# Early expert tiles in a decoder layer: a signal for each gather, their halves between the last sequence steps, and a shorter list

## The chip, the cores and the metric

The kernel runs on one core of one Trainium2 chip. The metric is the device time of one execution in microseconds.

## What is computed

A decoder layer on x of shape (16, 112, 256), in float32: 16 sequences of 112 tokens of width 256. Three sublayers follow each other, each added to its input and layer-normalized:

```
x = layernorm(x + S4D(x))            # W_in, causal conv of 4 taps, SiLU, long convolution by FFT, gate, W_out
x = layernorm(x + depool(x, ctx))    # RMS norms, W_in of 256x256, a decaying sum over the patches
logits = x @ Wr.T + br               # 8 experts
e = argmax(logits)                   # one expert for each token
x = layernorm(x + W2[e] @ relu(W1[e] @ x + b1[e]) + b2[e])    # 256 -> 1024 -> 256
```

## The kernel before

The kernel has three stages, in one program with a written order for each engine.

Stage A projects and convolves all 16 sequences. Stage B (`b_steps`, 20 steps s = 0 to 19) is a software pipeline over the sequences b: in step s the transform of b = s, its way back (`idft`) of s-1, the output projection (`project`) and first normalization of s-2, the second sublayer (`turn_x1`, `cross`) of s-3, and the router (`turn_x2`, `logit`) of s-4. TensorE turns (transposes) x1 and x2, ScalarE copies the turned tiles out of PSUM and applies the normalizations (L963, L965, `make_x2` at L1035), VectorE adds and measures, GpSimd computes the inverse roots (L730 to L745). The steps 16 to 19 are the emptying steps, in which no new sequence enters.

Stage C works on tiles of 128 tokens of one expert: tokens are ranked within their expert as their sequences come (`rank_token`, `rank_group`, `find_slot`), a list of tokens is made with a matmul of a place matrix (`in_place`) and token numbers (`parts`), rows are gathered from memory by GpSimd (`gather`), turned, multiplied with W1 (L1802) and W2 (L1821). The weights of all experts lie in SBUF by then; VectorE copies the W1 of each tile (`take_w1`, L1391).

Three tiles (EARLY = 3) are computed ahead of that loop, from the first 10 sequences alone (EARLY_SEQS). In step 15 `early_experts` computes which experts' full tiles these are and `early_tokens` which token goes where; in step 16 TensorE's `tokens_early` (L1698) and VectorE's `list_early` (L1242 to L1244) make the list `pick_e`, and GpSimd issues three gathers (`gather_early`, L752): number 0 ahead of the normalizations of sequences 14 and 13, numbers 1 and 2 behind them. SyncE loads the weights of tile 0 as soon as `expert_e` is set (L501, L506), those of tile 1 when all gathers have landed, and those of tile 2 when tile 0's have been used. A tile is turned (`turn_early`, L1667), moved by ScalarE (`move_early`, L943), multiplied with W1 in two halves (`hide_early(i, 0)` and `(i, 1)`, L1678), passed through ReLU in two halves (`relu_early`, L953), multiplied with W2 in two halves (`sum_up_early`, L1688) and added by VectorE (`sum_early`, L1250). All engines wait for `rows_e_loaded` at 48, that is for all three gathers.

TensorE's order in the steps 16 to 19 and behind them, before the change:

- step 16: idft(15), turn_x1(13), project(14), tokens_early, turn_x2(12), cross(13), logit(12)
- step 17: project(15), turn_x1(14), turn_x2(13), cross(14), logit(13), turn_early(0)
- step 18: turn_x1(15), cross(15), hide_early(0,0), turn_x2(14), hide_early(0,1), logit(14), rank_group
- step 19: turn_x2(15), sum_up_early(0,0), logit(15), sum_up_early(0,1)
- behind: rank_group of the last two sequences, turn_early(1), both halves of hide_early(1), the matmuls of the whole token list (L1774), both halves of sum_up_early(1), all of tile 2, then the loop over the other tiles (its first instruction is L1789).

ScalarE's: in step 17 last `move_early(0)`; in step 18 `relu_early(0, 0)` last; in step 19 `relu_early(0, 1)` ahead of the copy of x2; tile 1 behind the steps.

Of the kernel before, what the change touches and what calls it, by code (L numbers as in the profile page):

```python
# [30 lines left out]
P = 128  # L31
# [26 lines left out]
def constant_columns():  # L58
# [17 lines left out]
    put("iota", np.tile(np.arange(P), (P, 1)))  # L76
    put("early_no", np.tile(np.arange(EARLY) - FAR, (P, 1)))
    put("low_reset", np.tile((np.arange(LO) > 0).astype(float), (P, NB)))
# [35 lines left out]
def decoder_layer(nc, ins, out):  # L114
# [4 lines left out]
    with ExitStack() as ctx:  # L119
# [39 lines left out]
        logits = sb("logits", [L, NB * NE])  # L159
        early = sb("early", [P, EARLY * D + 96])  # L160

# [68 lines left out]
        def z_chunk(c):  # L230
# [43 lines left out]
        h_e, rows_t_e = two(FF), two(D)  # L274
        r = Region(early, EARLY * D + 96)
# [3 lines left out]
        token_ef, token_e, pick_e = r.cut(EARLY), r.cut(EARLY).bitcast(I32), r.cut(EARLY).bitcast(I32)  # L279
        e_bn = r.cut(6)  # L280
# [4 lines left out]
        by_expert = r.cut(EARLY_SEQS * NE, L).rearrange("p (b e) -> p b e", e=NE)  # L285
        tile_prev, tile_cap, is_early, early_in = (r.cut(EARLY_SEQS, L) for _ in range(4))
        in_tile_e = r.cut(EARLY_SEQS * EARLY, L).rearrange("p (b i) -> p b i", b=EARLY_SEQS)
# [73 lines left out]
        w1_e_loaded, w2_e_loaded = ([sem(f"{n}_loaded{q}") for q in range(2)] for n in ("w1_e", "w2_e"))  # L361
        expert_e_set, parts_e_set, token_e_ps, token_e_set, rows_e_loaded = (
            sem(s) for s in ("expert_e_set", "parts_e_set", "token_e_ps", "token_e_set", "rows_e_loaded"))
        rt_e_ps, rt_e_set, ht_e_ps, ht_e_set, f_e_ps, sum_e_set = (
# [94 lines left out]
        def _(sp):  # L459
# [48 lines left out]
            def step(pair, q):  # L508
# [13 lines left out]
                if 2 * pair + q == NB + 1:  # L522
                    sp.wait_ge(rows_e_loaded, 16 * EARLY)
                    load_early_w1(1)
                    load_early_w2(1)
# [44 lines left out]
        def _(pool):  # L570
# [179 lines left out]
            def gather_early(i):  # L750

                g.indirect_dma_start(rows_e[:, i, :], None, x2_early, bass.IndirectOffsetOnAxis(  # L752
                    ap=pick_e[:, i:i + 1], axis=0)).then_inc(rows_e_loaded, 16)

# [90 lines left out]
        def _(act):  # L845
# [111 lines left out]
            def step(pair, q):  # L957
# [40 lines left out]
                if (pair, q) == (1, 0):  # L998
                    a_gate(14)
                    for n in range(4, LA):  # L1000
                        a_plug(n)
                    a_gate(15)
                    act.wait_ge(k_sum, 2 * HT)
                    act.wait_ge(plug_set, LA)
                    a.activation(fall, plug, ACT.Relu, bias=const("m_part", L)).then_inc(fall_step, 1)
                    act.wait_ge(fall_step, 1)
                    a.activation(fall, fall, ACT.Exp, scale=-DECAY).then_inc(fall_step, 1)
                b, par, half = seq(pair, q, 3)
                if b is not None:
# [3 lines left out]
                if 2 * pair + q == NB + 2:  # L1013
                    make_x2(pair, q)
                if 2 * pair + q == NB + 3:
                    relu_early(0, 1)
# [5 lines left out]
                if 2 * pair + q == NB + 1:  # L1022
                    move_early(0)
                if 2 * pair + q == NB + 2:
                    relu_early(0, 0)

# [35 lines left out]

            move_early(1)
            relu_early(1, 0)
            act.wait_ge(in_tile_set, 1)
            a.activation(token_parts[:, :, 1, :], in_tile, ACT.Copy, scale=const("part", L)).then_inc(parts_set, 1)
            relu_early(1, 1)
            move_early(2)
# [7 lines left out]
        def _(dve):  # L1076
# [130 lines left out]
            def early_experts():  # L1207

                then_next(v.tensor_scalar(floor_e, total_e_ps, 1 / P, 0.5 / P - 0.5, ALU.mult, ALU.add))
                then_next(v.tensor_scalar(floor_e, floor_e, MAGIC, MAGIC, ALU.add, ALU.subtract))  # L1210
                then_next(v.tensor_tensor_scan(cap[:, 1:NE + 1], ones8, floor_e, 0.0, ALU.mult, ALU.add))
                then_next(v.tensor_scalar(cap[:, 1:NE + 1], cap[:, 1:NE + 1], float(EARLY), None, ALU.min))
                then_next(v.tensor_tensor(hits_e.rearrange("p (i e) -> p i e", e=NE),
                                          const("tile_no")[:, 0:EARLY * NE].rearrange("p (i e) -> p i e", e=NE),
                                          cap[:, 1:NE + 1].unsqueeze(1).to_broadcast([P, EARLY, NE]), ALU.is_ge))
                then_next(v.tensor_reduce(expert_f, hits_e.rearrange("p (i e) -> p i e", e=NE), AX_X, ALU.add))
                v.tensor_scalar(expert_e, expert_f, float(NE - 1), None, ALU.min).then_inc(expert_e_set, 1)
                then_next(v.tensor_tensor(d_e, cap[:, 1:NE + 1], cap[:, 0:NE], ALU.subtract))

            def early_tokens():  # L1220

                hot = one_hot[:, 0:EARLY_SEQS * NE].rearrange("p (b e) -> p b e", e=NE)
                within = tile_in[:, 0:EARLY_SEQS]
                wide = [L, EARLY_SEQS, EARLY]
# [12 lines left out]
                then_next(v.scalar_tensor_tensor(within, is_early, GONE, within, ALU.mult, ALU.add))  # L1237

# [7 lines left out]
            def sum_early(i):  # L1246

                dve.wait_ge(f_e_ps, i + 1)
                dve.wait_ge(rows_e_loaded, 16 * EARLY)
                v.tensor_tensor(rows_e[:, i, :], f_e[i], rows_e[:, i, :], ALU.add).then_inc(sum_e_set, 1)  # L1250
# [12 lines left out]
            def step(pair, q):  # L1263
# [62 lines left out]
                s = 2 * pair + q  # L1326
                if s + 1 in RANKED:
                    rank_token(RANKED.index(s + 1))
# [112 lines left out]
        def _(pe):  # L1441
# [260 lines left out]
            def step(pair, q):  # L1702
# [177 lines left out]
```

## Time and profile before

| | |
|---|---|
| median of 3 runs | 350.91 us (349.57 to 351.19) |
| the profiled execution | 349.82 us, span 347.9 us |
| TensorE matmul busy | 326.0 us (94%) |
| VectorE, ScalarE, GpSimd busy | 61%, 43%, 57% |
| mean granted TensorE clock | 0.975 of full |

The span is from the first to the last instruction of the profiled execution. All stretches of time below are microseconds from its start. A granted clock of 1.00 is 2.4 GHz, one of 0.50 is 1.2 GHz.

### The profile page before, as it was taken

The numbers are of one execution on the slowest core, as the hardware profiler recorded it, in microseconds if no ns is written. First come the engines' busy times: TensorE is split into PE (matmuls) and PEld (weight loads), VectorE is DVE, ScalarE is ACT, GpSimd is POOL, SyncE is SP. The second block draws the span as 40 slices with busy tenths as digits, with TensorE's granted clock in tenths as the row PEclk, the third lists the DMA queues.
The fourth block names the chain that finished last, engine by engine and source line by source line (L and its number), as shares of the span: only waits on it lengthen the run. The fifth ranks groups of instructions, "written<-read, shape, count | busy, mean of one in ns | idle before, by whom it ended". The sixth has DMA issues, their size and how long they took to land.

```text
span 347.9 us, 6577 instructions
## 1 busy us (share of the span) xinstructions
PE 326.0 (94%) x1923; PEld 256.0 (74%) x1924; DVE 213.7 (61%) x499; ACT 150.7 (43%) x383; POOL 199.8 (57%) x325
## 2 busy tenths in 40 slices
PE   7999989999999999999997899989999999999970
PEld 2555555566777788777785598889999999999950
DVE  6999995625977788788896246543344444344431
ACT  3888864246543444443454233333442234422320
POOL 4689990335587675786866412312764565565652
PEclk9999999999999999999999599999999999999995
DMA  7920002403467755665228689930210101101120
GB/s 176 359 56 2 2 0 62 160 0 106 126 187 222 204 172 160 187 209 174 84 86 296 217 289 390 346 163 2 75 48 22 41 30 27 34 29 34 30 49 22
DMA packets 19999, 42.43 MB, mean 122 GB/s; under 512 B 3761, under 2 KB 10905, under 8 KB 18554
## 3 DMA queue, kind: packets, MB, share of 16 engines
q1 hardware_dynamic: 17370, 37.32, 33.0%
q0 software_dynamic: 1872, 4.59, 4.5%
q8 instruction: 17, 0.28, 0.3%
q10 hardware_dynamic: 720, 0.08, 0.2%
q14 instruction: 20, 0.16, 0.1%
HBM read 37.16 MB, written 5.34 MB: 122 GB/s over the span
## 4 chain that ended last, share of the span: by engine, by line
PE 72%; DVE 11%; issue 5%; POOL 3%; DMA 3%; ACT 3%; SPq 0%; POOLq 0%; DVEq 0%; ACTq 0%
PE ps L1802 16%; PE ps L1821 14%; DVE stage_b L1123 8%; PE ps L1600 7%; PE ps L1622 7%; PE ps L1489 5%; PE ps L1538 4%; PE ps L1645 4%; PE ps L1539 4%; PE ps L1688 2%; PE ps L1649 2%; DMA w<-in_x_t 1%; PE ps L1678 1%; PE ps L1789 1%; PE ps L1657 1%
## 5 line engine op out<-in xcount | busy, mean ns | idle before, releaser
L1802 PEld LDWEIGHTS ps<-stage_b 128*128 128x128 f32 x480 | 55.8, 192 | 2.3 <-issue 1.6
L1802 PE MATMUL ps<-stage_b 128*128 128x128 f32 x480 | 56.2, 275 | 1.2 <-ACT stage_b L1060 1.2
L1821 PE MATMUL ps<-w,stage_b 128*128 x240 | 54.4, 380 | 0.9 <-DVE stage_b L1428 0.9
L1821 PEld LDWEIGHTS ps<-w,stage_b 128*128 128x128 f32 x240 | 44.5, 190 | 6.7 <-issue 1.3
L1271 DVE TENSOR_TENSOR stage_b<-ps,w 112x512 f32<-112x512 f32 x64 | 39.7, 682 | 13.4 <-PE ps L1539 11.3
L715 POOL TENSOR_TENSOR stage_b<-stage_b 112x512 f32<-112x512 f32 x16 | 21.3, 1334 | 37.9 <-DVE stage_b L1271 25.8
L1600 PEld LDWEIGHTS ps<-consts,stage_b 112*128 112x128 f32 x256 | 31.0, 192 | 7.3 <-issue 6.6
L1051 ACT ACTIVATE stage_b<-ps,b 128x128 f32<-128x128 f32 x120 | 32.6, 382 | 5.7 <-issue 5.7
L1060 ACT ACTIVATE stage_b<-ps 128x256 f32<-128x256 f32 x16 | 6.1, 383 | 64.4 <-PE ps L1789 64.4
L785 POOL DMA_INDIRECT stage_b<-x_rows,stage_b x18 | 28.3, 1571 | 6.8 <-issue 5.2
L1123 DVE SCALAR_TENSOR_TENSOR stage_b<-ps,w,stage_b 128x444 f32<-128x444 f32 (+2 forms) x48 | 31.1, 671 | 1.4 <-ACT stage_b L865 0.3
L1600 PE MATMUL ps<-consts,stage_b 112*128 112x112 f32 x256 | 31.1, 275 | 0.1
L1622 PE MATMUL ps<-w,stage_b 128*112 128x256 f32 x128 | 30.3, 380 | 0.0
L1391 DVE COPY stage_b<-w 128x2048 f32 x16 | 19.8, 1238 | 15.0 <-issue 11.3
L1452 PE MATMUL ps<-w 128*128 128x448 f32 x64 | 26.6, 543 | 1.2 <-DMA w<-in_x_t 1.2
L963 ACT ACTIVATE stage_b<-stage_b 112x256 f32<-112x256 f32 x16 | 9.6, 599 | 40.6 <-POOL stage_b L734 40.6
L1489 PE MATMUL ps<-w 128*128 128x448 f32 x64 | 26.7, 544 | 0.0
L1428 DVE TENSOR_TENSOR stage_b<-ps,shared 128x256 f32<-128x256 f32 x15 | 6.4, 425 | 29.6 <-PE ps L1821 28.9
L1622 PEld LDWEIGHTS ps<-w,stage_b 128*112 128x112 f32 x128 | 21.4, 177 | 3.8
L716 POOL TENSOR_TENSOR stage_b<-stage_b 112x512 f32<-112x512 f32 x16 | 20.6, 1288 | 0.0
L831 POOL DMA_INDIRECT out<-stage_b x15 | 15.8, 1051 | 8.4 <-POOL stage_b L828 8.1
L1162 DVE TENSOR_SCALAR stage_b<-stage_b 128x256 f32<-128x256 f32 x15 | 6.2, 413 | 21.4 <-POOL stage_b L826 21.4
(217 smaller groups left out, 601.1 us busy)
## 6 DMA issues: line engine op xcount, KB each, us to landing
w<-in_w SPq DMA_DIRECT2D x16, 512.0 KB, 4.6
w<-in_w SPq DMA_DIRECT2D x7, 1024.0 KB, 4.8
w<-in_w SPq DMA_DIRECT2D x16, 256.0 KB
stage_b<-in_ctx SPq DMA_DIRECT2D x16, 224.0 KB, 3.0
stage_b<-in_w SPq DMA_DIRECT2D x3, 1024.0 KB, 7.3
w<-in_x_t SPq DMA_DIRECT2D x4, 448.0 KB, 8.4
stage_b<-in_x SPq DMA_DIRECT2D x16, 112.0 KB, 3.2
x_rows<-stage_b SPq DMA_DIRECT2D x16, 112.0 KB
```

Of the source, the lines that this page charges most:

```text
L715: g.tensor_tensor(y_spec[:, 0, :], prod[:, 0, :], prod[:, 1, :], ALU.subtract)
L716: g.tensor_tensor(y_spec[:, 1, :], prod[:, 2, :], prod[:, 3, :], ALU.add).then_inc(y_set, 1)
L785: g.indirect_dma_start(rows[:, place, :], None, x2_rows, bass.IndirectOffsetOnAxis(ap=index, axis=0)).then_inc(rows_loaded[place], 16)
L1051: last = a.activation(h_t[:, par, m * P:(m + 1) * P], ps[:, 2 * par + m // 4, (m % 4) * P:(m % 4 + 1) * P], ACT.Relu, bias=b1[:, bass.ds(e ...
L1123: ins_ = v.scalar_tensor_tensor(acc[:, :, back:L], raw[:, :, 0:L - back], conv_w[:, h, tap:tap + 1], acc[:, :, back:L], ALU.mult, ALU.add)
L1271: last = v.tensor_tensor(prod[:, n, :], ps[0:L, x_part, :], spec[:, k_part, :], ALU.mult)
L1452: last_ = m.matmul(ps[:, h, 0:CW], w_in[:, k, h * P:(h + 1) * P], hid_t[:, k, bass.ds(c * CW, CW)], start=(k == 0), stop=(k == DT - 1))
L1489: last_ = m.matmul(ps[:, z_bank(unit), 0:CW], w_in[:, k, H + unit % HT * P:H + (unit % HT + 1) * P], hid_t[:, k, unit // HT * CW:(unit // ...
L1600: last_ = m.matmul(ps[:, 3, h * L:(h + 1) * L], y_spec[:, s, h * P:(h + 1) * P], const(name, L), start=(s == 0), stop=(s == 1))
L1622: last_ = m.matmul(ps[0:L, 4, 0:D], gated[:, par, h * L:(h + 1) * L], w_out[:, h, :], start=(h == 0), stop=(h == HT - 1))
L1802: last_ = m.matmul(ps[:, 2 * par + f // 4, (f % 4) * P:(f % 4 + 1) * P], w1_now[par][:, k, f * P:(f + 1) * P], rows_t[:, par, k * P:(k + 1 ...
L1821: last_ = m.matmul(ps[:, 4 + par, 0:D], h_t[:, par, f * P:(f + 1) * P], w2[:, e, f, :], start=(f == 0), stop=(f == FT - 1))
```

## The change

Each of the three gathers gets a semaphore of its own, and TensorE and VectorE wait for the one of their tile; SyncE still waits for all three. TensorE's order becomes:

- step 17: project(15), turn_x1(14), turn_x2(13), turn_early(0), cross(14), hide_early(0,0), logit(13)
- step 18: turn_x1(15), hide_early(0,1), cross(15), sum_up_early(0,0), turn_x2(14), sum_up_early(0,1), logit(14), rank_group
- step 19: turn_x2(15), turn_early(1), logit(15), hide_early(1,0)
- behind: rank_group, hide_early(1,1), both halves of sum_up_early(1), the matmuls of the token list, then tile 2 as before.

ScalarE's `relu_early(0, 0)` moves ahead of the copy of x1 (L1012) in step 18, `relu_early(0, 1)` behind `make_x2` of that step, and `move_early(1)` to the end of step 19. The list: instead of two sums over experts (the tile's number before and the cap) and five steps on them, the distance of each expert's first tile to each of the three tiles is computed in `early_experts` (`near_e`), and `early_tokens` has one multiply, one sum and one comparison; three steps go to `leave_out_early`, called in step 17.

```diff
@@ early_experts
-                then_next(v.tensor_tensor(d_e, cap[:, 1:NE + 1], cap[:, 0:NE], ALU.subtract))
+                then_next(v.tensor_tensor(near_e, numbers, cap[:, 0:NE].unsqueeze(1).to_broadcast(each), ALU.subtract))
+                then_next(v.scalar_tensor_tensor(near_e, hits, -FAR, near_e, ALU.mult, ALU.add))
@@ early_tokens
-                for o, per in ((tile_prev, cap[0:L, 0:NE]), (tile_cap, d_e[0:L])):
-                    then_next(v.tensor_tensor(by_expert, hot, per.unsqueeze(1).to_broadcast([L, EARLY_SEQS, NE]), ALU.mult))
-                    then_next(v.tensor_reduce(o, by_expert, AX_X, ALU.add))
-                then_next(v.tensor_tensor(is_early, tile_cap, within, ALU.is_gt))
-                then_next(v.tensor_tensor(early_in, tile_prev, within, ALU.add))
-                then_next(v.scalar_tensor_tensor(early_in, is_early, -FAR, early_in, ALU.mult, ALU.add))
-                then_next(v.tensor_tensor(in_tile_e, early_in.unsqueeze(2).to_broadcast(wide),
-                                          const("early_no", L).unsqueeze(1).to_broadcast(wide), ALU.is_equal))
+                then_next(v.tensor_tensor(by_expert, hot.unsqueeze(2).to_broadcast(all_e),
+                                          near_e[0:L].unsqueeze(1).to_broadcast(all_e), ALU.mult))
+                then_next(v.tensor_reduce(near_tile, by_expert, AX_X, ALU.add))
+                then_next(v.tensor_tensor(in_tile_e, near_tile, within.unsqueeze(2).to_broadcast(wide), ALU.is_equal))
...
-                then_next(v.scalar_tensor_tensor(within, is_early, GONE, within, ALU.mult, ALU.add))
+            def leave_out_early():
+
+                then_next(v.tensor_tensor(d_e, cap[:, 1:NE + 1], cap[:, 0:NE], ALU.subtract))
+                then_next(v.tensor_reduce(is_early, in_tile_e, AX_X, ALU.max))
+                then_next(v.scalar_tensor_tensor(tile_in[:, 0:EARLY_SEQS], is_early, GONE, tile_in[:, 0:EARLY_SEQS],
+                                                 ALU.mult, ALU.add))
@@ turn_early (and sum_early, with dve)
-                pe.wait_ge(rows_e_loaded, 16 * EARLY)
+                pe.wait_ge(rows_e_loaded[i], 16)
@@ TensorE's step
                     turn_x1(NB - 2)
                     turn_x2(NB - 3)
+                    turn_early(0)
                     cross(NB - 2)
+                    hide_early(0, 0)
                     logit(NB - 3)
-                    turn_early(0)
                 if s == NB + 2:
                     turn_x1(NB - 1)
+                    hide_early(0, 1)
                     cross(NB - 1)
-                    hide_early(0, 0)
+                    sum_up_early(0, 0)
                     turn_x2(NB - 2)
-                    hide_early(0, 1)
+                    sum_up_early(0, 1)
                     logit(NB - 2)
                     rank_group(RANKED.index(s))
                 if s == NB + 3:
                     turn_x2(NB - 1)
-                    sum_up_early(0, 0)
+                    turn_early(1)
                     logit(NB - 1)
-                    sum_up_early(0, 1)
+                    hide_early(1, 0)
@@ behind the steps
-            turn_early(1)
-            hide_early(1, 0)
             hide_early(1, 1)
+            sum_up_early(1, 0)
+            sum_up_early(1, 1)
 
             pe.wait_ge(parts_set, 2)
...
-            sum_up_early(1, 0)
-            sum_up_early(1, 1)
             turn_early(2)
```

## Rows read from the trace of the kernel before

**Rows 1.** The page: TensorE's granted clock in 40 slices, in tenths.

```profile
PEclk9999999999999999999999599999999999999995
```

**Rows 2.** Windows: length, busy us of PE, PEld, DVE, ACT, POOL; PEclk, DMA share, GB/s.

```profile
188.10:190.60 2.50, 0.82 (x4) 0.40 (x4) 1.04 (x4) 2.25 (x6) 2.16 (x5) 1.00 0.96 341
190.60:194.10 3.50, 3.39 (x10) 2.60 (x10) 0.61 (x2) 0.29 (x1) 2.18 (x5) 0.52 0.57 185
197.00:200.97 3.97, 3.97 (x13) 3.30 (x14) 0.97 (x3) 0.42 (x1) 0.00 (x0) 0.50 1.00 396
209.40:226.35 16.95, 15.86 (x123) 14.31 (x122) 10.02 (x33) 5.79 (x19) 5.51 (x6) 1.00 0.96 369
```

**Rows 3.** Timeline of TensorE: start, us, line, what, and in brackets the idle before it.

```profile
184.01 0.41 PE L1698 MATMUL ps<-w 112*128 112x6 bf16 x10 [0.52 <-DVE w L1234]
188.93 0.41 PE L1610 MATMUL ps<-consts,stage_b 112*128 112x112 f32 x2 [0.84 <-ACT stage_b L963]
190.61 1.96 PE L1645 MATMUL ps<-w_x,stage_b 128*112 128x256 f32 x4
194.26 0.69 PE L1667 MATMUL ps<-consts,early 128*128 128x128 f32 x2 [0.26 <-DMA early<-x_early,early]
195.91 0.63 PE L1610 MATMUL ps<-consts,stage_b 112*128 112x112 f32 x2 [0.96 <-ACT stage_b L963]
```

**Rows 4.** Timeline of GpSimd and ScalarE, then the chain's row of gather 2.

```profile
185.60 1.23 POOL L752 DMA_INDIRECT early<-x_early,early  x1 [1.46 <-DVE early L1244]
193.03 0.26 POOL L734 TENSOR_SCALAR stage_b<-stage_b 112x2 f32<-112x2 f32 x1
194.99 0.38 ACT L943 ACTIVATE stage_b<-ps 128x256 f32<-128x256 f32 x1 [4.09 <-PE ps L1667]
...
190.95 3.26 DMA early<-x_early,early
```

**Rows 5.** Timeline of VectorE.

```profile
181.44 0.17 DVE L1218 TENSOR_TENSOR early<-early 128x8 f32<-128x8 f32 x1
...
183.62 0.25 DVE L1233 TENSOR_SCALAR w<-w,consts 112x30 bf16<-112x30 f32 x1
...
183.87 0.16 DVE L1237 SCALAR_TENSOR_TENSOR stage_b<-w,stage_b 112x10 f32<-112x10 f32 x1
...
199.93 0.42 DVE L1315 TENSOR_TENSOR stage_b<-ps,stage_b 112x256 f32<-112x256 f32 x1 [4.20 <-PE ps L1649]
...
212.82 0.51 DVE L1367 TENSOR_TENSOR stage_b<-stage_b,consts 112x336 f32<-112x336 f32 x1
...
215.17 0.33 DVE L1376 TENSOR_TENSOR stage_b<-consts,stage_b 128x168 f32<-128x168 f32 x1
```

**Rows 6.** First weights; software queue's packets, MB (190.0 to 190.5, to 191.0); L785's landing.

```profile
182.59 0.38 SPq L501 DMA_DIRECT2D w<-in_w  x1
...
q0 software_dynamic: 6, 0.02, 11.9%
...
q0 software_dynamic: 28, 0.08, 40.6%
...
DMA to landing us min/median/max: 3.2/4.1/6.9
```

**Rows 7.** The chain that ended last: start, us, what.

```profile
177.69 0.86 PE ps L1645 x4
...
213.42 0.76 POOL stage_b L773
...
218.35 0.22 PE ps L1667 x2
218.57 0.52 issue
219.09 3.81 PE ps L1678 x32
222.90 3.46 PE ps L1688 x16
```

More of the change, by code:

```diff
@@ L76, in constant_columns @@
     put("iota", np.tile(np.arange(P), (P, 1)))
-    put("early_no", np.tile(np.arange(EARLY) - FAR, (P, 1)))
     put("low_reset", np.tile((np.arange(LO) > 0).astype(float), (P, NB)))
@@ L159, in decoder_layer @@
         logits = sb("logits", [L, NB * NE])
-        early = sb("early", [P, EARLY * D + 96])
+        early = sb("early", [P, EARLY * D + 112])
         w1_flat = sb("w1", [P, NE * DT * FF])
@@ L274, in decoder_layer @@
         h_e, rows_t_e = two(FF), two(D)
-        r = Region(early, EARLY * D + 96)
+        r = Region(early, EARLY * D + 112)
         rows_e = r.cut(EARLY * D).rearrange("p (i d) -> p i d", i=EARLY)
@@ L279, in decoder_layer @@
         token_ef, token_e, pick_e = r.cut(EARLY), r.cut(EARLY).bitcast(I32), r.cut(EARLY).bitcast(I32)
+        near_e = r.cut(EARLY * NE).rearrange("p (i e) -> p i e", e=NE)
         e_bn = r.cut(6)
@@ L284, in decoder_layer @@
         r = Region(w2_flat[:, at_:at_ + 512], 512)
-        by_expert = r.cut(EARLY_SEQS * NE, L).rearrange("p (b e) -> p b e", e=NE)
-        tile_prev, tile_cap, is_early, early_in = (r.cut(EARLY_SEQS, L) for _ in range(4))
+        by_expert = r.cut(EARLY_SEQS * EARLY * NE, L).rearrange("p (b i e) -> p b i e", i=EARLY, e=NE)
+        is_early = r.cut(EARLY_SEQS, L)
+        near_tile = r.cut(EARLY_SEQS * EARLY, L).rearrange("p (b i) -> p b i", b=EARLY_SEQS)
         in_tile_e = r.cut(EARLY_SEQS * EARLY, L).rearrange("p (b i) -> p b i", b=EARLY_SEQS)
@@ L361, in decoder_layer @@
         w1_e_loaded, w2_e_loaded = ([sem(f"{n}_loaded{q}") for q in range(2)] for n in ("w1_e", "w2_e"))
-        expert_e_set, parts_e_set, token_e_ps, token_e_set, rows_e_loaded = (
-            sem(s) for s in ("expert_e_set", "parts_e_set", "token_e_ps", "token_e_set", "rows_e_loaded"))
+        expert_e_set, parts_e_set, token_e_ps, token_e_set = (
+            sem(s) for s in ("expert_e_set", "parts_e_set", "token_e_ps", "token_e_set"))
+        rows_e_loaded = [sem(f"rows_e_loaded{i}") for i in range(EARLY)]
         rt_e_ps, rt_e_set, ht_e_ps, ht_e_set, f_e_ps, sum_e_set = (
@@ L522, in step @@
                 if 2 * pair + q == NB + 1:
-                    sp.wait_ge(rows_e_loaded, 16 * EARLY)
+                    for i in range(EARLY):
+                        sp.wait_ge(rows_e_loaded[i], 16)
                     load_early_w1(1)
@@ L752, in gather_early @@
                 g.indirect_dma_start(rows_e[:, i, :], None, x2_early, bass.IndirectOffsetOnAxis(
-                    ap=pick_e[:, i:i + 1], axis=0)).then_inc(rows_e_loaded, 16)
+                    ap=pick_e[:, i:i + 1], axis=0)).then_inc(rows_e_loaded[i], 16)
             counted_at = 0
@@ L1007, in step @@
                     a.activation(fall, fall, ACT.Exp, scale=-DECAY).then_inc(fall_step, 1)
+                if 2 * pair + q == NB + 2:
+                    relu_early(0, 0)
                 b, par, half = seq(pair, q, 3)
@@ L1014, in step @@
                     make_x2(pair, q)
-                if 2 * pair + q == NB + 3:
                     relu_early(0, 1)
@@ L1023, in step @@
                     move_early(0)
-                if 2 * pair + q == NB + 2:
-                    relu_early(0, 0)
+                if 2 * pair + q == NB + 3:
+                    move_early(1)
             def make_x2(pair, q):
@@ L1060, in move_rows @@
                 a.activation(rows_t[:, par, :], ps[:, 6, 0:D], ACT.Copy).then_inc(rt_set, 1)
-            move_early(1)
             relu_early(1, 0)
+            relu_early(1, 1)
             act.wait_ge(in_tile_set, 1)
             a.activation(token_parts[:, :, 1, :], in_tile, ACT.Copy, scale=const("part", L)).then_inc(parts_set, 1)
-            relu_early(1, 1)
             move_early(2)
@@ L1212, in early_experts @@
                 then_next(v.tensor_scalar(cap[:, 1:NE + 1], cap[:, 1:NE + 1], float(EARLY), None, ALU.min))
[L1213 to L1216, printed above, removed]
+                hits = hits_e.rearrange("p (i e) -> p i e", e=NE)
+                numbers = const("tile_no")[:, 0:EARLY * NE].rearrange("p (i e) -> p i e", e=NE)
+                each = [P, EARLY, NE]
+                then_next(v.tensor_tensor(hits, numbers, cap[:, 1:NE + 1].unsqueeze(1).to_broadcast(each), ALU.is_ge))
+                then_next(v.tensor_reduce(expert_f, hits, AX_X, ALU.add))
                 v.tensor_scalar(expert_e, expert_f, float(NE - 1), None, ALU.min).then_inc(expert_e_set, 1)
-                then_next(v.tensor_tensor(d_e, cap[:, 1:NE + 1], cap[:, 0:NE], ALU.subtract))
+                then_next(v.tensor_tensor(near_e, numbers, cap[:, 0:NE].unsqueeze(1).to_broadcast(each), ALU.subtract))
+                then_next(v.scalar_tensor_tensor(near_e, hits, -FAR, near_e, ALU.mult, ALU.add))
             def early_tokens():
@@ L1223, in early_tokens @@
                 within = tile_in[:, 0:EARLY_SEQS]
-                wide = [L, EARLY_SEQS, EARLY]
-                for o, per in ((tile_prev, cap[0:L, 0:NE]), (tile_cap, d_e[0:L])):
-                    then_next(v.tensor_tensor(by_expert, hot, per.unsqueeze(1).to_broadcast([L, EARLY_SEQS, NE]), ALU.mult))
-                    then_next(v.tensor_reduce(o, by_expert, AX_X, ALU.add))
-                then_next(v.tensor_tensor(is_early, tile_cap, within, ALU.is_gt))
-                then_next(v.tensor_tensor(early_in, tile_prev, within, ALU.add))
-                then_next(v.scalar_tensor_tensor(early_in, is_early, -FAR, early_in, ALU.mult, ALU.add))
-                then_next(v.tensor_tensor(in_tile_e, early_in.unsqueeze(2).to_broadcast(wide),
-                                          const("early_no", L).unsqueeze(1).to_broadcast(wide), ALU.is_equal))
+                wide, all_e = [L, EARLY_SEQS, EARLY], [L, EARLY_SEQS, EARLY, NE]
+                then_next(v.tensor_tensor(by_expert, hot.unsqueeze(2).to_broadcast(all_e),
+                                          near_e[0:L].unsqueeze(1).to_broadcast(all_e), ALU.mult))
+                then_next(v.tensor_reduce(near_tile, by_expert, AX_X, ALU.add))
+                then_next(v.tensor_tensor(in_tile_e, near_tile, within.unsqueeze(2).to_broadcast(wide), ALU.is_equal))
                 v.tensor_scalar(parts_e[:, :, 1, :], in_tile_e, const("part", L), None, ALU.mult).then_inc(parts_e_set, 1)
@@ L1248, in sum_early @@
                 dve.wait_ge(f_e_ps, i + 1)
-                dve.wait_ge(rows_e_loaded, 16 * EARLY)
+                dve.wait_ge(rows_e_loaded[i], 16)
                 v.tensor_tensor(rows_e[:, i, :], f_e[i], rows_e[:, i, :], ALU.add).then_inc(sum_e_set, 1)
@@ L1326, in step @@
                 s = 2 * pair + q
+                if s == NB + 1:
+                    leave_out_early()
                 if s + 1 in RANKED:
```

## The prediction

> **What bounds the kernel now.** I read the page first. TensorE is busy for 94% of the span (the table), and its granted clock drops in one slice before the end [rows 1]. The windows around that slice give four stretches [rows 2]. From 188.1 to 190.6 us TensorE has 0.82 us of work. Then it runs at half clock until 200.97, with another gap from 194.1 to 197.0. From 197.0 its matmuls are unbroken, and 3.97 us later the clock is back. From 209.4 to 226.35, where the tile loop begins, it is nearly full at full clock. So the end of the kernel moves with whatever starts TensorE earlier between 183 and 209 us; the later stretch has no gap worth more than 0.5 us, and from 226.35 the order is untouched.
>
> The timeline of TensorE names the gaps [rows 3]. 184.01: `tokens_early` sat 0.52 us for the list. 188.93 and 190.09: the turns of sequences 14 and 13 wait for ScalarE, which waits for GpSimd. 194.26: `turn_early(0)`. 195.91: `turn_x1(15)`, waiting for L963. The ScalarE and GpSimd rows, read in the timeline of the same stretch, tell why [rows 4]: GpSimd issues gather 0 at 185.60 and only then normalizes sequence 14; gathers 1 and 2 go out at 189.56 and 190.95; `turn_early(0)` needs all three; ScalarE stands at `move_early(0)` until 194.99 and holds up L963 of sequence 15, whose input was ready at 193.3 (L734: 193.03 and 0.26 long).
>
> **Part 1, the list.** Before, from L1218 to the first of the parts is 181.44 to 183.62, 2.18 us in nine steps, and L1237 (0.16) stands ahead of L1285 [rows 5]. After: two ops on 24 elements (0.19 and 0.20, between the 0.17 of 8 elements and the 0.33 of 168), one multiply and one sum over 240 elements, one comparison of 30 (0.19). For 240 the trace has 168 elements at 0.33 and 336 at 0.51 [rows 5]; between them 0.41. With 0.03 from each to the next: 0.22 + 0.23 + 0.44 + 0.44 + 0.22 = 1.55. The parts are ready 0.63 us earlier; TensorE ends `project(14)` at 183.49 and so gains the 0.5 it sat. VectorE, which reaches L1242 by its own work, also drops L1237: pick_e comes about 0.84 earlier and gather 0 goes out at 184.8. Bounds: 0.3 and 0.51 for a 240-element op move this by 0.2 either way.
> The three steps put into `leave_out_early` (0.17 + 0.19 + 0.16 and gaps, 0.6) run at step 17 before `rank_token`, where VectorE next has nothing for 4.2 us [rows 5]. Without that cover they would cost 0.6.
> GpSimd is 0.84 earlier everywhere: `turn_x1(14)` at 188.1, `turn_x2(13)` at 189.25 to 189.45.
>
> **Part 2, a signal for each gather, and `turn_early(0)` ahead of `cross(14)`.** What is late next is gather 0 itself. It was issued at 185.60, but the software queue's first 6 packets are seen between 190.0 and 190.5 and 28 more by 191.0, while the early weights (issued from 182.59 on) fill the engines until then [rows 6]. The three gathers together show 144 packets, so one is 48, and at 28 in half a microsecond the first landed near 191.2. Gather 2, on emptier engines, needed 3.26 [rows 4]. Issued 0.84 earlier it is still behind w2_e(0), whose issue hangs on expert_e, which doesn't move. I take the landing as 191.2; the bounds are 188.1 (184.8 + 3.3) and 191.7 (184.8 + 6.9, the longest of the other gathers [rows 6]). So TensorE waits at `turn_early(0)` from 189.45 to 191.2, and `cross(14)`, which began at 190.61, stands behind it: that is a new wait and costs 0.9 there. The clock will still fall, since 187.6 to 191.2 is emptier than the stretch that made it fall before.
> The Trainium skill, "DMA: Bandwidth & Descriptors", section "Queues, rings and completion order", says that each DMA engine takes turns between its queue rows packet by packet. By that rule gather 0 would not wait for all that was queued before it; the trace shows no packet of it for over 3 us after its instruction's end. What it would give is the first rival.
>
> **Part 3, the new order.** From 191.2 TensorE has work without a gap. `hide_early(0,0)` needs w1_e(0) (issued 182.59, lands in 4.8 to 7.2) and `move_early(0)`, which ends about 192.3, under `cross(14)`. `turn_x1(15)` needs L963: gather 1 and 2 at 188.7 and 190.1, L734 done near 192.5, L963 at 193.1; TensorE is not there before 195. `cross(15)` needs L1012, now behind `relu_early(0,0)` (1.14 and 0.6 of value load): covered by `hide_early(0,1)`, 1.9. If that cover were gone it would cost 1.7. `turn_x2(15)` needs `cross(15)` plus about 3.0 (the row at 199.93 to L745's end, then 0.6), covered by both `sum_up_early(0,·)` with turn, logit and ranks, 4.3. At the end, `rank_group(4)` to the last parts is 4.6 (209.6 to 214.2), now under `hide_early(1,1)` and both sums of tile 1, 1.9 + 3.46 = 5.4 [rows 7].
> Work from 191.2 to the loop at full clock, from the chain and timeline rows [rows 3, 7]: `turn_early` 0.22, `cross` 1.30, half hide 1.90, logit 0.32, turn 0.19, half hide 1.90, `cross` 1.30, sum 1.73, turn 0.19, sum 1.73, logit and ranks 0.62, turn, turn, logit 0.73, `move_early(1)` not hidden 0.20, half hide 1.90, ranks 0.20, half hide 1.90, sums 3.46, tokens 0.57, then as before 0.22 + 0.52 + 3.81 + 3.46 = 8.01. Together 28.4: 219.6. Half clock: with the 3.97 us from unbroken matmuls to the full clock [rows 2] it lasts to 195.2 and takes half of 4.0, 2.0: 221.6. Bounds: no fall, 0; as long as before, 10.2 us, 5.1.
> So the loop starts at 221.6 instead of 226.35, 4.7 us earlier.
>
> **Part 4, what is behind.** After the tokens only 8.0 us of TensorE's work is left before the loop, instead of 11.5. The row gathers need 0.73 to their issue and 3.2 to 6.9 to landing: 7.6 at most. But 5 MB (w1_e(2), b2, w2 of 7, w2_e(2), w2 of 5) are then on the queue from about 203.5; at 400 GB/s (396 and 369 in the last two windows of [rows 2]) they end near 216 to 217, and the gathers behind them land by 218 to 219. Hidden, with 2 to 3 us left. The copy of w1 (215 to 217.5) is hidden as well. SyncE waits for all three gathers as before, 0.8 earlier; w1_e(1) and w2_e(1) land by 202.7, needed after 204. Tile 2's weights go out 3 us earlier and are needed 5 earlier; before, w2_e(2) was issued 12.6 us ahead of its use.
>
> **The sum.** The profiled execution took 349.82: minus 4.7 is 345.1. The runs are 349.57 to 351.19 with a median of 350.91, so that execution is among the short ones, and the half-clock stretch may well be longer in others; I add 0.8 and predict 345.9.
>
> **Rivals.**
> 1. Gather 0 lands by 189.4, as the earlier issue gets it in ahead of w2_e(0). `cross(14)` then starts at 189.7, 1.75 earlier than in my sum, and the clock may not fall at all: 217.9 to 219.9, total 341.4 to 343.5. For it: 3.26 on empty engines. Against: packets only from 190.0. 17%.
> 2. Part of the gain is given back: half clock into 199 or 200, or the row gathers land past 221.6 behind the 5 MB. 1.75 to 3 us gained, 347 to 348.2. 10%. With 3 us more of it no change beyond the noise: 10%.
> 3. Slower: the clock stays at half through the dense stretch. In 190.6 to 194.1 TensorE was busy for 3.39 of 3.50 us and it did not come back [rows 2]. The loop then starts at 219.6 plus half of what follows 191.2; that equals 226.35 if the clock is half until 204.7, and is slower by over 0.5% from 208.2 on (351.6 and up). 6%.
> 4. My forecast, 3 to 6 us gained, 344 to 347: 57%. Its own range.
>
> A measurement of this kernel tells about 0.5% (1.75 us) from nothing. Faster by more: 17 + 57 + 10 = 84%; within: 10%; slower: 6%. The range goes from the middle of rival 1 to the near edge of no change, 342.8 to 348.8.
>
> **What the profile after would show.** L1698 right behind L1622 at 183.5 with no gap; L752's first at 184.8; `turn_early(0)` (L1667) near 191.2, waiting for the gather, ahead of L1645; half clock from about 190 to 195 and no gap in it; L1678 beginning about 193.5; L773 not waited for; the loop's L1789 near 221.6. I am wrong if the first L1667 stands before 190 (rival 1), if the half-clock stretch ends after 199, if TensorE waits at L1012's result or at the first L1789 for rows, or if L1667 is much later than 191.7.

## The result, and the profile after

The changed kernel's median is 348.69 us (346.52 to 352.53, 20 runs) against 349.67 (348.54 to 352.67, 20 runs) of the kernel before: ratio 0.9956, 95% interval 0.9938 to 0.9974. That is 0.44% faster, a gain clear of zero, but a third of the 1.4% forecast. A ratio here is not the quotient of the two medians, which can differ from it by up to 0.3 points (here it is 0.9972), so a tenth of a point means nothing. The median lies at the very edge of the range of 342.8 to 348.8, and it does so only because the median of before over 20 runs is 1.2 us below that of the first three, from which the prediction started.

The timeline of TensorE after (start, us, line, what, idle before it and its releaser), to be laid beside [rows 3, 7]:

```profile
183.18 0.41 PE L1707 MATMUL ps<-w 112*128 112x6 bf16 x10
185.30 1.96 PE L1631 MATMUL ps<-w,stage_b 128*112 128x256 f32 x8
187.90 0.41 PE L1619 MATMUL ps<-consts,stage_b 112*128 112x112 f32 x2 [0.64 <-ACT stage_b L966]
189.06 0.41 PE L1642 MATMUL ps<-consts,stage_b 112*128 112x112 f32 x2 [0.75 <-ACT stage_b L1039]
192.09 0.69 PE L1676 MATMUL ps<-consts,early 128*128 128x128 f32 x2 [2.62 <-DMA early<-x_early,early]
192.57 1.91 PE L1654 MATMUL ps<-w_x,stage_b 128*112 128x256 f32 x4
...
216.14 3.81 PE L1687 MATMUL ps<-stage_b,w 128*128 128x128 f32 x32 [0.52 <-issue]
221.69 3.72 PE L1697 MATMUL ps<-stage_b 128*128 128x256 f32 x16 [1.73 <-DMA stage_b<-in_w]
225.24 0.38 PE L1798 MATMUL ps<-consts,stage_b 128*128 128x128 f32 x2
```

L1707 (`tokens_early`) has lost its 0.52 us of idle time. L1676 is `turn_early(0)`: it now stands ahead of `cross(14)` (L1654) and sits 2.62 us for gather 0. L1687 and L1697 at 216 and 221.7 are the third early tile; between them TensorE sits 1.73 us for a load of weights. L1798 opens the tile loop, at 225.24 instead of 226.35 by the chain, 226.19 by the timeline: 0.95 earlier, and the span is 347.0 instead of 347.9. `project(15)` (L1631) comes 0.83 earlier than the 186.13 of before, so from there on the new order gave back nearly all that it earned.

The windows of the same stretches (us, then busy us of TensorE, weight load, VectorE, ScalarE, GpSimd; granted clock; DMA share; GB/s), beside [rows 2]:

```profile
187.30:192.10 4.80, 0.83 (x5) 0.41 (x5) 1.03 (x3) 2.50 (x6) 3.95 (x8) 0.85 0.92 327
192.10:197.40 5.30, 5.30 (x19) 4.60 (x20) 1.03 (x3) 1.64 (x4) 0.91 (x3) 0.50 0.42 141
197.40:215.20 17.80, 17.48 (x140) 15.97 (x139) 8.91 (x45) 7.48 (x23) 2.85 (x9) 1.00 0.85 320
215.20:225.30 10.10, 7.85 (x58) 6.99 (x55) 6.41 (x16) 2.67 (x9) 4.75 (x5) 1.00 1.00 357
```

TensorE has 0.83 us of work in 4.8, then 5.3 us without a gap at half clock, then 17.8 nearly full. The last line holds 2.25 us of idle time while the DMA engines are busy throughout.

The chain that ended last names the two transfers (start, us, what):

```profile
184.56 7.48 DMA early<-x_early,early
...
206.61 0.35 SPq L503
...
207.00 0.43 SPq L560
...
207.48 0.43 SPq L569
...
208.67 12.97 DMA stage_b<-in_w
221.69 3.72 PE ps L1697 x16
```

Gather 0 lands 7.5 us after its issue. L503, L560, L569 and the load issued at 208.67 are SyncE's: the third early tile's W1, b2, the W2 of expert 7, and the third early tile's W2, each of 1 MB, one behind the other. The first needed 6.8 us to its landing (the longest of L503's three), b2 9.3:

```profile
DMA to landing us min/median/max: 4.6/4.8/6.8
DMA to landing us min/median/max: 9.3/9.3/9.3
```

So b2 landed at 216.3 and the last of the four at 221.64: 5.3 us for the two MB behind b2, 2.7 for each.

### The profile page after: what moved, and what is told of

Its sections match the earlier page's. It is cut to its first block, busy times and chain, and to the rows that moved or that the text cites. A ratio compares the mean times of both kernels' runs of the same rounds, so it can differ in the third digit from the quotient of the medians.

```text
span 347.0 us, 6576 instructions
## 1 busy us (share of the span) xinstructions
PE 324.0 (93%) x1923; PEld 255.3 (74%) x1924; DVE 213.0 (61%) x497; ACT 151.2 (44%) x383; POOL 200.3 (58%) x325
## 4 chain that ended last, share of the span: by engine, by line
PE 72%; DVE 14%; DMA 6%; POOL 2%; issue 2%; ACT 1%; SPq 1%; ACTq 1%; DVEq 0%; POOLq 0%
PE ps L1811 16%; PE ps L1830 15%; DVE stage_b L1126 9%; PE ps L1609 7%; PE ps L1631 7%; PE ps L1498 5%; PE ps L1547 4%; PE ps L1654 4%; DMA stage_b<-in_w 4%; PE ps L1548 4%; DMA early<-x_early,early 2%; PE ps L1658 2%; PE ps L1687 1%; PE ps L1697 1%; PE ps L1666 1%
## 5 line engine op out<-in xcount | busy, mean ns | idle before, releaser
L1631 PE MATMUL ps<-w,stage_b 128*112 128x256 f32 x128 | 30.3, 380 | 0.0
L1631 PEld LDWEIGHTS ps<-w,stage_b 128*112 128x112 f32 x128 | 21.3, 177 | 3.8
```

Source lines behind the costliest of these rows:

```text
L1631: last_ = m.matmul(ps[0:L, 4, 0:D], gated[:, par, h * L:(h + 1) * L], w_out[:, h, :], start=(h == 0), stop=(h == HT - 1))
```

## The experiments

All ratios are to the kernel before, with its runs on the same chip; the experiments 1 to 4, 5 to 8 and 9 to 12 ran on three different chips. "Loop" is the start of the first L1789 or its equal. In some traces everything up to step 16 lies some 2 us later or earlier; for such a comparison I give the time from the start of `project(15)` to the loop: 40.06 us before (186.13 to 226.19), 39.94 after (185.30 to 225.24).

**1. The list alone.** The list and `leave_out_early` of the change, in the order of before:

```diff
             def turn_early(i):
-                pe.wait_ge(rows_e_loaded[i], 16)
+                for n in range(EARLY):
+                    pe.wait_ge(rows_e_loaded[n], 16)
@@ steps 17 to 19 and behind: TensorE's and ScalarE's order of before
```

> The new list and leave_out_early in the order of before, and all three gathers waited for together again (as before, though on three signals). Theory A (the new order earns its gain but pays it back in a wait for gather 0, in half clock and in a wait for the third tile's W2): the list alone brings 0.5 to 0.9 us, ratio 0.997 to 0.999, and the loop starts 0.5 to 0.9 us before 226.2. Rival B (all of the measured 0.44% is the list's, the order brings nothing): ratio 0.9956, the same as the whole change.

Measured: 0.9982 (0.9961 to 1.0003), 349.56 us. The loop is at 225.26, 0.93 earlier, `project(15)` to the loop 40.00. The list gives what theory A said. The ratio fits A, but its interval excludes neither no gain at all nor nearly the whole change's 0.44%. By the profiles the list is nearly all of it (0.93 of 0.95 us), so there A and rival B say the same: what the new order earned, it paid back.

**2. The third early tile's W2 ahead of expert 7's.**

```diff
             for e in (7, 5, 4, 6):
-                if e == 5:
+                if e == 7:
                     sp.wait_ge(f_e_ps, 1)
                     load_early_w2(2)
```

> The change with the load of the third early tile's W2 issued right behind b2 and ahead of the load of expert 7's W2 (1 MB less in front of it). Theory A: it lands some 2.6 us earlier, the 1.73 us that TensorE sat for it at 221.69 are gone, the loop starts near 223.5, ratio to before about 0.991. Rival C (the wait only stands where another end comes next, the row gathers or b2 and the copy of W1): the loop stays within 0.5 us of 225.2, ratio 0.995 to 0.997.

Measured: 0.9899 (0.9865 to 0.9933), 346.06 us. The timeline of TensorE at the third tile:

```profile
215.02 3.81 PE L1687 MATMUL ps<-stage_b,w 128*128 128x128 f32 x32 [0.52 <-issue]
218.66 3.91 PE L1697 MATMUL ps<-stage_b 128*128 128x256 f32 x16
222.41 0.38 PE L1798 MATMUL ps<-consts,stage_b 128*128 128x128 f32 x2
```

L1697 follows without the 1.73 us. One line of SyncE's order more than doubles the gain. In this trace the half clock also was shorter (192.2 to 195.6), so the 2.8 us by which the loop starts ahead of the change's are 1.7 of the wait and about 1 of the clock. Rival C falls: neither the row gathers nor b2 came next.

**3. A clear way for gather 0.** The first tile's W2 is issued when gather 0 has landed:

```diff
@@ SyncE, step 15
                     load_early_w1(0)
-                    load_early_w2(0)
@@ SyncE, behind the stores of step 16
+                if 2 * pair + q == NB:
+                    sp.wait_ge(rows_e_loaded[0], 16)
+                    load_early_w2(0)
```

> The change with the load of the first early tile's W2 held until gather 0 has landed, so that only that tile's W1 is ahead of the gather. Theory A: gather 0 lands near 188.5 to 189.5 instead of 192.05, turn_early(0) runs right behind turn_x2(13), and TensorE's gap of 2.6 us is gone; W2 then lands near 194, needed at 201. The whole gain passes on to the loop only as far as the third tile's W2 allows, since its issue hangs on x2 of sequence 15, which comes earlier too: 2 to 3 us earlier, ratio about 0.987 to 0.99. Rival D (the gather's landing is its own latency, not the queue): it still lands 7 us after its issue, ratio as the whole change, 0.9956.

Measured: 0.9931 (0.9895 to 0.9967), 348.76 us. TensorE's timeline, then a window (columns as above):

```profile
189.10 0.41 PE L1644 MATMUL ps<-consts,stage_b 112*128 112x112 f32 x2 [0.74 <-ACT stage_b L1041]
189.35 0.39 PE L1678 MATMUL ps<-consts,early 128*128 128x128 f32 x2
189.62 1.12 PE L1656 MATMUL ps<-w_x,stage_b 128*112 128x256 f32 x4
...
212.32 3.81 PE L1689 MATMUL ps<-stage_b,w 128*128 128x128 f32 x32 [0.52 <-DMA w<-in_w]
220.10 5.41 PE L1699 MATMUL ps<-stage_b 128*128 128x256 f32 x16 [3.97 <-DMA stage_b<-in_w]
225.35 0.38 PE L1800 MATMUL ps<-consts,stage_b 128*128 128x128 f32 x2
```

```profile
187.30:191.60 4.30, 2.91 (x19) 2.35 (x19) 1.43 (x4) 2.82 (x7) 3.55 (x7) 1.00 0.46 131
```

The DMA view of the change, 187 to 189 and 189 to 190, then of this kernel, 187.5 to 188 (q1 has the loads, q0 the gathers; packets, MB, share):

```profile
q1 hardware_dynamic: 80, 0.66, 96.3%
...
q0 software_dynamic: 31, 0.09, 23.7%
...
q0 software_dynamic: 30, 0.11, 52.1%
```

The gather's part of theory A holds. In the change the gathers' first packets come after 189, here before 188; gather 0 lands 4.2 us after its issue instead of 7.5, `turn_early(0)` (L1678) runs right behind the turn, and the clock doesn't fall there. The other traces agree: 7.1 to 7.9 us in the experiments 2, 4, 5, 6 and 10, which have the first tile's W2 ahead of the gather, and 5.1 and 5.7 in 7 and 11, which hold it back. So rival D falls. TensorE is 3.8 us ahead of the change at the third tile, although it waited 1.23 us for the parts of the token list on the way (L1787, for GpSimd's L778). It then sits 3.97 us for W2, and 1 us into the matmuls that follow the clock falls: the same 16 matmuls of L1699 take 5.41 us instead of 3.72. W2 was issued at 203.99, 4.7 us earlier than in the change, and landed 16.07 us later, only 1.6 us earlier. The loop is at 225.35 against 225.24. So the whole gain, expected at 2 to 3 us, was eaten in this execution; the ratio is 0.25 points below the change's, which the intervals don't separate.

**4. turn_early(0) behind cross(14).**

```diff
-                    turn_early(0)
                     cross(NB - 2)
+                    turn_early(0)
```

> The change with turn_early(0) behind cross(14) instead of ahead of it. Theory A: cross(14) starts at 189.3 at full clock and ends near 190.6; turn_early(0) still waits for the gather until 192.1; TensorE's work after it is 1.3 us less, so the loop starts 1.3 us (all at full clock) to 2.2 us (what cross cost at half clock) earlier, ratio 0.990 to 0.992. Rival E (the place of the wait doesn't matter, since the rise of the clock is put off by as much): no change to the whole change, 0.9956.

Measured: 0.9938 (0.9904 to 0.9972), 348.37 us. `cross(14)` started at 189.28, the third tile's W1 part at 214.73 instead of 216.14, but L1697 again sat, 2.26 us, and again ran at reduced clock (5.39 us): loop at 226.03. Neither side is settled by this run, since the wait for W2 lies over it.

**5. One wait again.** The second experiment's kernel, with TensorE waiting for all three gathers.

```diff
-                pe.wait_ge(rows_e_loaded[i], 16)
+                for n in range(EARLY):
+                    pe.wait_ge(rows_e_loaded[n], 16)
```

> The second experiment's kernel (third tile's W2 issued ahead of expert 7's), with TensorE waiting for all three gathers again before each early tile. It prices the own signals without the wait for W2 over them. Theory A: the last gather lands about 1.1 us after the first (the list alone had it at 193.30, the whole change had the first at 192.09), so the loop starts about 1.1 us later than the second experiment's 222.4, ratio near 0.993. Rival F (a signal of its own is worth 3 us or more, as gathers 1 and 2 were issued 4 and 5.4 us after gather 0): loop after 225, ratio 0.998.

Measured: 1.0001 (0.9976 to 1.0025), 348.98 us: 1% slower than the second experiment. TensorE:

```profile
195.62 0.66 PE L1677 MATMUL ps<-consts,early 128*128 128x128 f32 x2 [6.03 <-DMA early<-x_early,early]
```

It sat 6.03 us instead of 2.67, `project(15)` to the loop 41.84 instead of 37.37. Rival F is right: by the ratios a signal for each gather is worth some 3.5 us in the new order (2 to 5 by both intervals), not 1.1. I had taken the last gather's landing from experiment 1, 3.2 us after its issue at 189.87; here it came 5.3 us after its issue at 190.04. It landed 1.5 and 1.9 us behind gather 0 in the traces of the change and of experiment 2, here 2.8, so the profile's 4.5 us are at the high end. The own signals in the order of before were not run.

**6. Fillers, W2 ahead.** The second experiment's kernel with unused matmuls in the gaps:

```diff
                     project(NB - 1)
+                    fill(2)
                     turn_x1(NB - 2)
+                    fill(3)
                     turn_x2(NB - 3)
+                    fill(10)
                     turn_early(0)
```

> The second experiment's kernel with 2, 3 and 10 matmuls of 512 columns on ones, into a PSUM bank that nobody reads before it is overwritten, in TensorE's three gaps before turn_x1(14), turn_x2(13) and turn_early(0); they compute nothing that is used. Theory A (the half clock costs what TensorE is busy in it, over two): the clock stays at 1.00, cross(14) and the half hide cost 1.3 and 1.9 instead of 2.6 and 2.2 to 3.1, the loop starts 1.9 us (what the second experiment's trace shows, 191.87 to 195.6) to 2.7 us earlier than without, ratio near 0.983. Rival G (the fillers themselves delay the two turns and their followers as much as they give, or the clock falls anyway): within 0.5 us of the second experiment, 0.990.

Measured: 0.9863 (0.983 to 0.9897), 344.77 us. Windows of that trace, which up to here lies some 2.5 us later as a whole (its clock was at half from 7.7 to 11.1 us, far ahead of this stretch):

```profile
189.50:194.00 4.50, 4.07 (x20) 1.63 (x18) 1.03 (x3) 2.51 (x6) 3.75 (x7) 1.00 0.92 335
194.00:198.60 4.60, 4.60 (x37) 4.38 (x38) 1.71 (x8) 2.62 (x8) 1.41 (x5) 1.00 0.24 54
```

The clock stays at 1.00, and `project(15)` to the loop takes 35.62 us (187.51 to 223.13) against 37.37: 1.75 us, near the low end of what theory A said. By the ratios it is 0.36 points, with intervals that overlap. That the fillers kept the clock up is shown by the profile; what this is worth in the run times is not.

**7. Both loads moved** (edits of 2 and 3 together).

> Both loads moved: the first tile's W2 held until gather 0 has landed, and the third tile's W2 ahead of expert 7's. Theory A (in the third experiment TensorE did its work up to the third tile 3.8 us earlier than in the whole change, and then sat 3.97 us for the third tile's W2, which the SyncE queue delivers in order at 2.6 us for 1 MB): that W2 lands 2.6 us earlier, near 217.5, the loop starts near 221 to 221.5, ratio 0.983 to 0.986. Rival H (W2 is not in order but lands when it lands, near 220): the loop stays at 225, ratio 0.993.

Measured: 0.9867 (0.9833 to 0.9901), 345.08 us. `project(15)` to the loop is 35.02 us. There is no wait for W2 (L1699 at 218.63 behind L1689 at 214.78), which supports delivery in order and not rival H; it landed just as L1689 ended, so nothing was to spare. Gather 0 landed 5.1 us after its issue this time, TensorE sat 0.29 us more than in experiment 3, and the clock fell:

```profile
191.60:195.20 3.60, 3.58 (x12) 2.92 (x12) 0.34 (x1) 1.55 (x5) 2.13 (x4) 0.53 0.67 172
```

**8. cross(14) first, W2 ahead** (edits of 2 and 4).

> The second experiment's kernel with turn_early(0) behind cross(14). Theory A: without the wait for W2 over it, taking cross(14) out from behind the gather shows: loop 1.0 to 1.8 us earlier than the second experiment's 222.4, ratio 0.985 to 0.987. Rival E (the clock pays it back: TensorE's work before the gather is at full clock, but the half clock then lasts as much longer): 0.990, as the second experiment.

Measured: 0.9858 (0.9821 to 0.9895), 344.30 us. The ratio is what theory A said, 0.4 points under experiment 2; the profiled execution is what rival E said: 37.41 us from `project(15)` to the loop against 37.37, with half clock from 190.7 to 197.5 instead of 192.2 to 195.6. But that execution was not the common one: four of the six runs took 343.4 to 344.4 us at a mean granted clock of 0.989 to 0.991, two, the profiled one among them, 346.3 us at 0.98. Single executions differ in how long the clock is down by more than this edit is worth, and the intervals of 2 and 8 overlap; it stays open.

**9. The kernel before, with W2 ahead** (edit of 2 on the kernel before).

> The kernel before, with only the load of the third early tile's W2 moved ahead of expert 7's. Theory A: in the kernel before TensorE never sat for that load (no gap at L1688 of tile 2), so moving it gives nothing, ratio 0.998 to 1.002; it is the new order that makes the load late. Rival I (the move helps by itself, through less contention): 0.994 or less.

Measured: 0.9989 (0.9968 to 1.0011), 349.37 us. Nothing, as theory A said, and the interval excludes rival I: the load is late only under the new order.

**10. Fillers, W2 where the change has it** (edit of 6 on the change).

> The change with the fillers of the sixth experiment (unused matmuls that keep the clock) and the loads where the change has them. Theory A: the third tile's W2 lands near 221.6 whatever TensorE does before, so what the clock gives is lost in a longer wait there: ratio 0.993 to 0.997, against 0.986 with W2 ahead. Rival J (the two add up): 0.6 points under the whole change, 0.990.

Measured: 0.9913 (0.9879 to 0.9947), 347.69 us. TensorE's timeline:

```profile
213.69 3.81 PE L1687 MATMUL ps<-stage_b,w 128*128 128x128 f32 x32 [0.52 <-issue]
218.82 3.72 PE L1697 MATMUL ps<-stage_b 128*128 128x256 f32 x16 [1.32 <-DMA stage_b<-in_w]
```

The wait is there, 1.32 us, but W2 landed near 218.8, not near 221.6: it was issued at 206.28 instead of 208.67, and 12.5 us later it was there. So "whatever TensorE does before" was wrong. The load starts from x2 of sequence 15, moves with TensorE's work up to there, and costs what it takes in the queue. The profiled execution was again of the rarer kind: five of the twelve runs took 343.8 to 345.9 us at a mean clock of 0.989 or more, seven 347.3 to 350.1 at 0.984 to 0.986. In those the clock may have fallen behind the wait for W2, as in the experiments 3 and 4; no trace shows it. The ratio lies between both theories' and is 0.5 points worse than with W2 ahead (0.9863). Experiments 2, 6 and 10 and the change thus make a square in which the load's place is worth 0.5 to 0.57 points and the fillers 0.36 to 0.43, each uncertain by some 0.4 to 0.5. By the quotients of the medians it is 0.6 to 0.9 for the load and 0.1 to 0.3 for the fillers. So the load's place counts beyond the noise, and what the fillers are worth in run time is not settled.

**11. Both loads moved and fillers** (7 with 2, 3 and 2 fillers).

> The seventh experiment's kernel (first tile's W2 held until gather 0 has landed, third tile's W2 ahead) with 2, 3 and 2 unused matmuls in the three gaps, to keep the clock up without a wait. Theory A: no half clock and no wait for the gather; the loop starts 33.5 us after project(15) instead of 35.0, ratio 0.979 to 0.984. Rival K (the next bound is the row gathers or the token list, and takes the rest): as the seventh, 0.987.

Measured: 0.9852 (0.9815 to 0.989), 344.09 us. The profiled execution has no half clock before the end and 34.0 us from `project(15)` to the loop (185.31 to 219.31), the shortest of all, its span 341.0. The ratio lies between what theory A and rival K said, and its interval holds both. The median, 344.09, is the same as that of 12, although this stretch is 1.4 us shorter in the profile: two of the six runs took 346.1 and 346.4 us at a mean clock of 0.985, the other four 342.9 to 344.3 at 0.991 to 0.993. The wait for gather 0, 0.42 us, was not quite gone.

**12. cross(14) first, W2 ahead, and fillers** (8 with fillers: 2 and 3 before the turns, 5 behind `cross(14)`).

> The eighth experiment's kernel (turn_early(0) behind cross(14), third tile's W2 ahead) with 2 and 3 unused matmuls before the two turns and 5 behind cross(14). Theory A: no half clock, which took 190.7 to 197.7 there at a cost of some 2.6 us (5.2 us of it busy), so the loop starts 35 us after project(15) instead of 37.4, ratio 0.980 to 0.984. Rival K: as the eighth, 0.986.

Measured: 0.983 (0.9802 to 0.9859), 344.13 us: 1.7% faster than the kernel before, the lowest ratio of the study and the steadiest runs (343.89 to 344.82, all six at a mean clock of 0.989 or more), though the intervals of 6, 7, 8 and 11 overlap with this one. `project(15)` to the loop is 35.36 us (185.63 to 220.99):

```profile
187.60:193.30 5.70, 4.76 (x22) 2.34 (x21) 2.07 (x6) 3.02 (x8) 4.68 (x10) 1.00 0.85 313
193.30:221.00 27.70, 26.67 (x200) 23.96 (x200) 15.06 (x61) 11.28 (x35) 7.81 (x15) 1.00 0.91 354
```

## Why the prediction was wrong

**Part 1, the list: right.** The 240-element steps took 0.41 and 0.40 (0.41 said), the parts stood ready, `tokens_early` had no gap, and gather 0 went out at 184.56 (184.8 said). The list alone brought 0.93 us in the profile, 0.5 to 0.9 expected of experiment 1, and 0.18% by the ratio, which is not clear of zero.

**Part 2, the gather: the mechanism right, the size short.** TensorE waits at `turn_early(0)` with `cross(14)` behind it, as said. It went on at 192.09, where 191.2 was said and 191.7 was the bound. The 191.2 took the software queue's 48th packet for the landing of gather 0. In the change that queue has 50 packets by 191.0, and gather 0 lands at 192.04: so packets of gather 1, issued at 188.53, must be among the 50. Whether the 0.84 us of earlier issue bought anything can't be read, as before the three gathers shared one signal. An early landing (rival 1) came only when the first tile's W2 was out of the way (experiment 3). By the Trainium skill's rule of taking turns ("DMA: Bandwidth & Descriptors", section "Queues, rings and completion order") an engine drains a whole packet, some 9 to 17 descriptors, before it turns to the next queue. The first tile's W2 is 8 pieces of 8 KB on each of the 16 engines (the 80 packets of the DMA view above are 0.66 MB), so by that rule an engine's share may be a single packet, and the gather may have to wait for all of it. Whether the gather was ready before these packets began no run shows; experiment 3 shows that the load is what the gather waits for.

**Part 3, order and clock: the order right, the half clock too short.** The work from `turn_early(0)` to the loop was put at 28.4 us at full clock. Measured are 33.15 us (192.09 to 225.24), of which 2.68 are half of the 5.36 us at half clock up to 197.45 (2.0 said), and 1.73 the wait for W2; 28.74 remain.

**Part 4, what is behind: this step failed.** It put TensorE's wait for the third tile's W2 at nothing. It said that "tile 2's weights go out 3 us earlier and are needed 5 earlier; before, w2_e(2) was issued 12.6 us ahead of its use" (w2_e(2) is that W2), and took that for cover, without a landing for this load. Measured is a wait of 1.73 us. The load was needed at 219.96, 2.8 us earlier than before. It was issued 1.45 us earlier (208.67 against 210.12), since it no longer waited for the first tile's sums, but it landed no sooner, since the loads ahead of it hadn't moved: the first of them went out at 206.61 against 206.77, because SyncE's turn there hangs on x2 of sequence 15, behind `cross(15)`, and that came hardly sooner (its store at 204.91 against 205.07).

Before, nearly all of the 12.6 us was used up. The trace of before records the last update of this load's signal at 221.78, 0.96 us ahead of its use at 222.74; four of the updates are missing in it, so 0.96 is the most that was to spare.

The forecast had these loads on the queue from 203.5 and reckoned 400 GB/s. By that the fourth MB is there at 214.0, 4 us before the 218.1 at which this forecast needed it; so comparing that estimate with this load as well would not have shown the wait. What was mis-sized is the start, 206.61 and not 203.5 (1.57 us of it are the gather and the clock), and the time of the first load, 6.8 us and not 2.6. The load times stood in the trace of before: L501's load, the first of the row, had needed 7.2 us, and b2, issued at 207.16, had landed after 9.3, at 216.4. Two more MB at 400 GB/s make 221.7, which is where W2 landed in both kernels. Experiment 2 removes the wait by the order of two loads (0.9956 to 0.9899), and 9 shows that the same edit does nothing before the change.

**The sum.** The loop was forecast at 221.6 and came at 225.24, 3.64 us later: 0.89 by the gather, 0.68 by the clock, 1.73 by W2, 0.34 not accounted for. With W2's wait gone the ratio is 0.9899, about 1% and within the forecast's own 3 to 6 us (3.5); that experiment 2 had a shorter half clock as well is part of it. The rest of the forecast 4.7 is the gather and the clock, on which experiments 6, 7 and 12 work. Rival 2 said that part or all of the gain is given back, but to a longer half clock (to 199 or 200; it ended at 197.45) or to the row gathers; these were waited for in none of the profiles of the change and the experiments. Rival 3 (a clock that stays down) did not occur.

## What to carry to other kernels

When work on the critical engine is moved earlier, list every transfer that the moved work and its followers consume, with issue and landing, not just the first that comes to mind: a load that was never waited for may have had no slack. A load must be covered for its time in the queue behind the others, and not for its own: here 6.8 us for the first MB and 2.7 for each of the last two. Issuing it earlier helps only if what is ahead of it moves too. And in this kernel a pause that looks harmless can be paid twice, first as a pause and again at half clock; where it can't be removed, unused matmuls in it kept the clock up in all four traces that have them, and gave 1.75 us in one pair of traces (2 and 6), while the run times alone don't settle the gain.

## What the runs showed of the hardware that I had not expected

After a wait of 3.97 us for W2, in the midst of dense work, the clock fell, and not in the wait but 1 us behind it: the 16 matmuls of L1699 (experiment 3) took 5.41 us, 3.72 without. Windows of experiment 3 from the end of the wait:

```profile
220.10:221.05 0.95, 0.95 (x4) 0.87 (x5) 0.95 (x1) 0.00 (x0) 0.00 (x0) 1.00 1.16 345
221.10:224.50 3.40, 3.40 (x10) 2.68 (x9) 0.12 (x1) 0.00 (x0) 0.00 (x0) 0.50 0.98 390
```

After the 1.32 us of experiment 10 and the 1.73 of the change it held, after the 2.26 of experiment 4 it fell; four traces make no rule. Experiments 3 and 7 are the same program up to the loads behind step 19; the clock held in the one and fell in the other at 191.7, after pauses of 0.64, 0.74 and in the second 0.29 us more, and gather 0 landed 4.2 us after its issue in one and 5.1 in the other. The same gather needed 7.5 us in the change. The last of the three gathers took 3.2 us in experiment 1 and 5.3 in experiment 5. Such scatter between executions, 1 to 3 us in this stretch, is as large as what single edits in it are worth, so for them many runs decide, and not one trace; the mean clock that each run reports tells whether the profiled one was of the common kind.
